# Low-pass kernel on Trainium2: the last layer in 64-row tiles, GpSimd for the low part of y_rest, and a new order of loads and splits

## The chip, the cores and the metric

One Trainium2 chip, all 8 cores, each with the same program on two of the sixteen images; the cores exchange nothing. The metric is the device time of the slowest core in microseconds (us). TensorE is called PE here (PEld is its weight load), VectorE DVE, ScalarE ACT, GpSimd POOL, and SyncE, which issues the transfers of x and out, SP.

## The reference

For x of shape (16, 64, 64, 768) in float32:

```python
xs = jnp.einsum('bhwc,dc->bhwd', x, W1) + b1        # 768 -> 192 channels
xs = jax.nn.gelu(xs, approximate=False)
xs = fft_low(xs)     # per channel: 64x64 FFT, centre 32x32 kept, inverse, abs
xs = jnp.einsum('bhwd,cd->bhwc', xs, W2) + b2       # 192 -> 768 channels
return x + xs
```

## The kernel before, in words

An image is 32 tiles of 128 tokens. Two tiles are a pair (32 pairs A0 to A31 on a core), four tiles are a group (16 groups B0 to B15); tokens of one group and 128 of the 768 output channels are a unit (6 units a group, 96 in all). To keep float32 accuracy every product is made from a rounded high part and a low part (value minus high part): ACT makes the high part, another engine subtracts.

Steps, as `ORDER` (L55) lists them for every engine alike:

- **A** (a pair): ACT and DVE split x into `xhi` and `xlo` (`split_x`, L456 and L583); PE multiplies with W1 (`mm1`, L339) into the banks `ps_h`, alternately by tile; DVE adds b1 and the two halves (`hid_tile`, L587); ACT applies the gelu; DVE makes `hid_lo`; PE filters along one image axis (`filter_w_pair`, L348); ACT stages the result and writes it to `rows` in memory. POOL keeps a running sum for the corner of the filter (L706 to L717) and, in six steps, makes `w2_lo` (L725).
- **Y** (an image): SP reads `rows` back as `cols` (channels 0 to 127) and `cols_rest` (channels 128 to 191, 64 of them, two column halves v in the two halves of the partitions) in four chunks (`read_cols`, L251); PE filters along the other axis (`y_bank`, L371), DVE stores and corrects, ACT takes absolute values.
- **B** (a group): the last layer. For the 128 main channels there are `y_hi` and `y_lo`. For the 64 rest channels `y_rest` holds the high part in 64 partitions and the low part in the other 64, and W2's rest rows stand twice. So a unit is five matmuls of 128 rows by 512 columns: two with `y_rest` (`rest_products`, L389), two with `y_hi` (`hi_products`, L407), one with `y_lo` (`lo_product`, L415), all into one of four banks `ps_o`, unit u in bank u mod 4. The unit may start when unit u-4 was added (L398). DVE adds bank, b2 and x into x (`add_unit`, L647), SP stores halves of a group (`store`, L236). The y of a group is split on ACT (`split_rest` L493, `split_main` L505) and on DVE (`split_rest` L627, `split_main` L634, called from `split_y` L642); there are two slots, so the y of group b waits until group b-2 is through PE (L498, L513).

x lies in 10 slots of a group each. Groups 10 to 15 are loaded into the slots of groups 0 to 5 when those are stored (`reload`, L246), so A20 to A31 need stores of B0 to B5; SP issues in program order and is held by each wait. `LATE_TILES` (tiles 40 to 42) are split in step B3 instead of an A step.

The order is A0 to A17, C0 (corner sums), A18, A19, Y0, B0 to B3, A20, A21, B4, A22, A23, B5, A24 to A31, B6 with F (the last filter), C1, B7 around Y1, then B8 to B15.

## Time and profile before

| | us |
|---|---|
| median of 3 runs (283.05 to 284.26) | 283.37 |
| the profiled execution, its own time | 282.99 |
| its span on the slowest core (core 6) | 281.2 |
| spans of the eight cores | 277.7 to 281.2 |
| PE busy | 269.4 (96%) |
| DVE busy | 232.1 (83%) |
| ACT busy | 133.7 (48%) |
| POOL busy | 56.4 (20%) |

A matmul's record overlaps the next one's, so PE's busy share says only that PE hardly ever rests; what a matmul costs is the distance from its start to the next start. The granted TensorE clock is 0.997 to 1.000 on every core. Times in a timeline are from the start of the span.

### The profile page before, as it was taken

To read this page: it belongs to the slowest core of one execution; us is meant where nothing else is said; L and a number is where in the kernel's file an instruction comes from. 1 tells how busy PE (TensorE), PEld (TensorE's weight loads), DVE (VectorE), ACT (ScalarE), POOL (GpSimd) and SP (SyncE) were. 2 spreads that over 40 slices of the span, in tenths; PEclk is the share of its full clock that TensorE was granted. 3 is DMA by queue.
4 is the path that set the end of the run, shared out by engine and by line. 5 is a ranking of instruction groups with operands and counts; after the bars stand their busy time and mean duration, and the time that the engine had idled before them with its cause. 6 is when DMAs were issued, how large, how long until landed. Compare 5 with 4: busy or idle time off the path is not lost.

```text
span 281.2 us, 4396 instructions; the slowest of 8 cores (277.7 to 281.2 us)
## 1 busy us (share of the span) xinstructions
PE 269.4 (96%) x1559; PEld 242.7 (86%) x1559; DVE 232.1 (83%) x410; ACT 133.7 (48%) x251; POOL 56.4 (20%) x74
## 2 busy tenths in 40 slices
PE   7699999999999899999999999999999999999994
PEld 5598999999999897887989899999889888888882
DVE  3489999999997587988997979996668888888873
ACT  4457766787664583225544537774017522222200
POOL 0005332867435100000221102443100000000000
PEclk9999999999999999999999999999999999999998
DMA  7999999999895400778999978697695276666667
GB/s 172 247 306 288 329 290 256 286 321 220 229 253 144 102 0 22 272 249 293 348 289 309 331 226 328 211 232 181 138 244 202 77 259 225 224 222 228 224 222 228
DMA packets 51557, 64.85 MB, mean 231 GB/s; under 512 B 10832, under 2 KB 47056, under 8 KB 51536
## 3 DMA queue, kind: packets, MB, share of 16 engines
q1 hardware_dynamic: 42832, 58.29, 70.2%
q10 hardware_dynamic: 8704, 6.29, 7.4%
q8 instruction: 12, 0.20, 0.3%
q14 instruction: 9, 0.07, 0.1%
HBM read 33.12 MB, written 31.46 MB: 230 GB/s over the span
## 4 chain that ended last, share of the span: by engine, by line
PE 68%; DVE 14%; DMA 9%; issue 3%; ACT 2%; POOL 1%; SPq 1%; ACTq 0%; DVEq 0%
PE ps_h L325 12%; PE ps_o L404 8%; PE ps_o L412 8%; PE ps_o L405 8%; PE ps_o L413 8%; PE ps_o L386 8%; PE ps_o L420 8%; DVE xlo L585 6%; PE ps_h L326 5%; DMA x<-w1t_dram 3%; DVE hid_lo L606 3%; DMA x<-xt_dram 3%; DMA rows<-filt 2%; DVE hid L596 2%; DVE hid L600 2%
## 5 line engine op out<-in xcount | busy, mean ns | idle before, releaser
L325 PE MATMUL ps_h<-w1s,xhi 128*128 128x384 f32 x360 | 104.4, 358 | 0.2 <-DVE xlo L585 0.2
L326 PE MATMUL ps_h<-w1s,xlo 128*128 128x192 f32 x360 | 90.1, 250 | 0.0
L651 DVE SCALAR_TENSOR_TENSOR x<-ps_o,b_cols,x 128x512 f32<-128x512 f32 x96 | 69.2, 747 | 17.8 <-PE ps_o L420 17.7
L326 PEld LDWEIGHTS ps_h<-w1s,xlo 128*128 128x128 f32 x360 | 68.7, 191 | 0.1
L325 PEld LDWEIGHTS ps_h<-w1s,xhi 128*128 128x128 f32 x360 | 67.5, 188 | 0.9 <-DVE xlo L585 0.8
L585 DVE TENSOR_TENSOR xlo<-x,xhi 128x768 fp32r<-128x768 f32 x60 | 60.4, 1007 | 0.8 <-ACT xhi L466 0.8
L466 ACT ACTIVATE xhi<-x 128x768 fp32r<-128x768 f32 x60 | 49.7, 834 | 18.4 <-PE ps_h L326 9.2
L715 POOL TENSOR_TENSOR diff<-hid 128x192 f32<-128x192 f32 x30 | 21.4, 715 | 117.3 <-ACT hid L474 117.2
L404 PE MATMUL ps_o<-y_rest,w_hi 128*128 128x512 f32 x96 | 38.4, 400 | 0.3 <-DVE x L651 0.3
L412 PE MATMUL ps_o<-y_hi,w_hi 128*128 128x512 f32 x96 | 38.1, 397 | 0.0
L413 PE MATMUL ps_o<-y_hi,w_lo 128*128 128x512 f32 x96 | 38.1, 396 | 0.0
L405 PE MATMUL ps_o<-y_rest,w_lo 128*128 128x512 f32 x96 | 38.0, 396 | 0.0
L420 PE MATMUL ps_o<-y_lo,w_hi 128*128 128x512 f32 x96 | 37.7, 396 | 0.0
L502 ACT ACTIVATE y_rest<-cols_rest 64x256 fp32r<-64x256 f32 x32 | 13.3, 415 | 49.1 <-PE ps_o L420 48.9
L473 ACT ACTIVATE hid_hi<-hid 128x384 fp32r<-128x384 f32 x32 | 16.8, 525 | 36.7 <-DVE hid L600 36.6
L596 DVE TENSOR_TENSOR hid<-ps_h,b_rows 128x192 f32<-128x192 f32 x60 | 21.0, 351 | 6.8 <-PE ps_h L326 6.0
L717 POOL TENSOR_TENSOR corner_acc<-corner_acc,diff 128x192 f32<-128x192 f32 x30 | 24.6, 819 | 2.3
L606 DVE TENSOR_TENSOR hid_lo<-hid,hid_hi 128x384 fp32r<-128x384 f32 x32 | 23.6, 737 | 1.0 <-ACT hid L474 1.0
L404 PEld LDWEIGHTS ps_o<-y_rest,w_hi 128*128 128x128 f32 x96 | 18.1, 188 | 5.0 <-DVE x L651 0.8
L600 DVE TENSOR_TENSOR hid<-ps_h,hid 128x192 f32<-128x192 f32 x60 | 21.1, 352 | 1.1
L412 PEld LDWEIGHTS ps_o<-y_hi,w_hi 128*128 128x128 f32 x96 | 18.1, 188 | 4.6 <-ACT y_hi L515 0.2
L420 PEld LDWEIGHTS ps_o<-y_lo,w_hi 128*128 128x128 f32 x96 | 18.1, 188 | 4.4
(52 smaller groups left out, 296.1 us busy)
## 6 DMA issues: line engine op xcount, KB each, us to landing
out_dram<-x SPq DMA_DIRECT2D x30, 768.0 KB, 5.2
x<-xt_dram SPq DMA_DIRECT2D x29, 768.0 KB, 8.0
rows<-filt ACTq DMA_DIRECT2D x32, 192.0 KB, 6.9
cols<-rows SPq DMA_DIRECT2D x16, 256.0 KB, 8.0
cols_rest<-rows SPq DMA_DIRECT2D x16, 128.0 KB, 7.2
x<-xt_dram SPq DMA_DIRECT2D x8, 192.0 KB, 7.4
out_dram<-x SPq DMA_DIRECT2D x6, 256.0 KB, 3.0
x<-xt_dram SPq DMA_DIRECT2D x2, 384.0 KB, 6.9
```

The costliest lines, as they stand in the source:

```text
L325: nc.tensor.matmul(h[:, 0:2 * D], hi, w1s[:, k, :], start=k == 0, stop=False)
L326: return nc.tensor.matmul(h[:, D:2 * D], lo, w1s[:, k, 0:D], start=False, stop=k == KC - 1)
L404: nc.tensor.matmul(o[:], w2_hi[:, 1, c], both, start=True, stop=False)
L405: nc.tensor.matmul(o[:], w2_lo[:, 1, c], both, start=False, stop=False)
L412: nc.tensor.matmul(o[:], w2_hi[:, 0, c], hi, start=False, stop=False)
L413: nc.tensor.matmul(o[:], w2_lo[:, 0, c], hi, start=False, stop=False)
L420: nc.tensor.matmul(o[:], w2_hi[:, 0, c], lo, start=False, stop=True).then_inc(s_o, 1)
L466: nc.scalar.activation(xhi[:, t % X_TILES, :, :], x_tile(t), ACT.Copy).then_inc(s_xhi, 1)
L585: nc.vector.tensor_tensor(xlo[:, t % X_TILES, :, :], x_tile(t), xhi[:, t % X_TILES, :, :].bitcast(F32), ALU.subtract).then_inc(s_xlo, 1)
L600: nc.vector.tensor_tensor(h, bank[:, 0:D], h, ALU.add).then_inc(s_pre, 1)
L606: nc.vector.tensor_tensor(hid_lo[:, a % 2, :, :], hid[:, a % 2, :, :], hid_hi[:, a % 2, :, :].bitcast(F32), ALU.subtract).then_inc(s_hlo, 1)
L651: nc.vector.scalar_tensor_tensor(x_unit, ps_o[u % O_BANKS][:].rearrange("p (t n) -> p t n", t=GTILES), b2_cols[:, k:k + 1], x_unit, ALU.ad ...
```

## The change

In pairs of units (p = u // 2) 2 to 11 and 24 to 45 (`ROW_PAIRS`) the last layer is made of matmuls of 64 rows. One uses the lower 64 partitions, its neighbour the upper 64, each for another unit and bank. `y_rest` has the high part of both column halves in its lower partitions and the low part in its upper ones; a new tile `y_upper` has the high part in the upper partitions. A pair is nine steps of two such matmuls (five in the first half, four in the second, where the units change sides) in place of ten matmuls of 128 rows. Pairs go in quartets: first half of p, first half of p+1, second half of p, second half of p+1. Units of pairs 0 to 11 and 24 to 47 rotate over six banks (`ps_o` and, while no A step uses them, `ps_h`).

ACT's `split_rest` has four activations in place of two; the subtraction for `y_rest` moves from DVE to POOL for all groups but 0 and 8; POOL's corner sum is made in place. `reload` loads half a slot ahead of the next group's two stores and the other half after them. Splits of tiles 40 to 48 move, the DVE's `y_lo` of some groups comes ahead of the group's adds, chunk 2 of `cols` is read after load 18 rather than 19, and the last group is stored in five pieces rather than six.

```diff
+ROW_PAIRS = ((2, 12), (24, 46))
+PAIR_BANKED = ((0, 12), (24, 48))
+PAIRS_OF_FIRST = 12
+LAST_STORES = ((0, 2), (2, 3), (3, 4), (4, 5), (5, 6))
+LATE_AFTER = {(LATE_STEP, 1): LATE_TILES[:2], (LATE_STEP, KC - 1): LATE_TILES[2:], (LATE_STEP + 1, KC - 1): [LATE_TILE + 6]}
+DELAYED = {LATE_TILE // 2: [LATE_TILE + 3], LATE_TILE // 2 + 1: [LATE_TILE + 4, LATE_TILE + 5], LATE_TILE // 2 + 2: [LATE_TILE + 7, LATE_TILE + 8]}
-BLOCKS_FIRST = (0, 2, 3)
+BLOCKS_FIRST = (0, 1, 2)
+SPLIT_FIRST = (2, 8, 10, 12, 14)
-COLS_AFTER = {12: 0, 16: 1}
+COLS_AFTER = {12: 0, 16: 1, 18: 2}
...
+        def o_bank(u):
+            if within(u // 2, PAIR_BANKED):
+                turn = u // 2 + 2 * (u // 2 < PAIRS_OF_FIRST)
+                return (ps_o + ps_h)[2 * (turn % 3) + u % 2]
+            return ps_o[u % O_BANKS]
...
-            def reload(g):
+            def reload(g, pair):
                 sp.wait_ge(s_out[g % X_SLOTS], 2 * 16)
-                load(2 * g)
-                load(2 * g + 1)
+                load(2 * g + pair)
...
             for b in range(1, ALL_GROUPS - X_SLOTS):
+                reload(X_SLOTS + b - 1, 0)
                 store(b, 0, HALF)
-                reload(X_SLOTS + b - 1)
                 store(b, HALF, KC)
+                reload(X_SLOTS + b - 1, 1)
...
+            def wait_for_banks(u):
+                p = u // 2
+                if p == 0:
+                    pe.wait_ge(s_pre, LATE_TILE)
...
+                elif p == 25:
+                    pe.wait_ge(s_add, UNITS_BEFORE_Y + 2)
...
+                else:
+                    pe.wait_ge(s_add, 2 * (p - 3) + 2)
+            def row_products(u, upper):
+                b, k = divmod(u, KC)
+                own, c = slice(DR * upper, DR * (upper + 1)), slice(k * P, (k + 1) * P)
...
+                steps = [(w2_hi[own, 1, c], rest), (w2_hi[own, 0, c], hi), (w2_lo[own, 0, c], hi), (w2_hi[own, 0, c], lo)]
+                if u % 2 == 0 and not upper:
+                    steps.insert(1, (w2_lo[own, 1, c], rest))
...
+            def row_half(p, second):
+                b, k = divmod(2 * p, KC)
+                units = (2 * p + 1, 2 * p) if second else (2 * p, 2 * p + 1)
+                if second:
+                    for half in s_row:
+                        pe.wait_ge(half, row_pairs_up_to(p))
...
+                count = HALF + 1 if second else HALF + 2
+                for step in range(count):
...
+                    for upper in range(2):
+                        w, y = row_products(units[upper], upper)[step]
+                        ins = nc.tensor.matmul(o_bank(units[upper])[:], w, y, start=step == 0 and not second, stop=step == count - 1 and second,
+                                               tile_position=(DR * upper, 0))
+                        if step == count - 1:
+                            ins.then_inc(s_o if second else s_row[upper], 1)
+            def row_quartet(p):
+                row_half(p, False)
+                row_half(p + 1, False)
+                row_half(p, True)
+                row_half(p + 1, True)
...
-                for v in range(2):
-                    own = slice(v * DR, (v + 1) * DR)
-                    ins = nc.scalar.activation(y_rest[own, b % 2, :, :, v, :], y_of(cols_rest, g)[own], ACT.Abs)
-                ins.then_inc(s_yrest_hi, 1)
+                lower, upper = slice(0, DR), slice(DR, P)
+                nc.scalar.activation(y_rest[lower, b % 2, :, :, 0, :], y_of(cols_rest, g)[lower], ACT.Abs)
+                nc.scalar.activation(y_upper[upper, b % 2, :, :, 1, :], y_of(cols_rest, g)[upper], ACT.Abs).then_inc(s_yrest_hi, 1)
+                nc.scalar.activation(y_rest[lower, b % 2, :, :, 1, :], y_of(cols_rest, g)[upper], ACT.Abs)
+                nc.scalar.activation(y_upper[upper, b % 2, :, :, 0, :], y_of(cols_rest, g)[lower], ACT.Abs).then_inc(s_yrest_hi, 1)
...
+            def split_rest(b, pairs):
+                pool.wait_ge(s_acc, pairs)
+                for v in range(2):
+                    own = slice(v * DR, (v + 1) * DR)
+                    pool.wait_ge(s_yrest_hi, 2 * b + 1 + v)
...
+                    nc.gpsimd.tensor_tensor(y_rest[DR:P, b % 2, :, :, v, :], y_of(cols_rest, b % GROUPS)[own],
+                                            (y_rest, y_upper)[v][own, b % 2, :, :, v, :].bitcast(F32), ALU.subtract).then_inc(s_yrest, 1)
```

## Rows read from the trace of the kernel before

**Rows 1.** The page's first part: busy time, share of the span, instructions of each engine.

```profile
PE 269.4 (96%) x1559; PEld 242.7 (86%) x1559; DVE 232.1 (83%) x410; ACT 133.7 (48%) x251; POOL 56.4 (20%) x74
```

**Rows 2.** Busy time by stage: window, length, engines (count), PE clock, DMA share, GB/s.

```profile
103.60:132.40 28.80, 28.47 (x121) 22.36 (x120) 24.16 (x40) 11.11 (x22) 0.00 (x0) 1.00 0.59 195
132.40:194.90 62.50, 62.06 (x386) 58.70 (x385) 56.70 (x105) 33.58 (x62) 16.47 (x22) 1.00 0.92 276
207.60:218.20 10.60, 10.60 (x96) 10.60 (x95) 8.92 (x14) 6.72 (x12) 0.00 (x0) 1.00 0.70 235
218.20:277.10 58.90, 58.85 (x253) 47.03 (x251) 47.08 (x76) 12.52 (x27) 0.00 (x0) 1.00 0.61 215
```

**Rows 3.** Timeline of PE inside B9: start, length, what.

```profile
225.82 0.39 PE L412 MATMUL ps_o<-y_hi,w_hi 128*128 128x512 f32 x1
...
228.16 0.39 PE L412 MATMUL ps_o<-y_hi,w_hi 128*128 128x512 f32 x1
```

**Rows 4.** Timeline of PE's weight loads in the same stretch.

```profile
225.82 0.19 PEld L413 LDWEIGHTS ps_o<-y_hi,w_lo 128*128 128x128 f32 x1
```

**Rows 5.** Groups by line and form: busy us, mean ns of one, idle before.

```profile
L651 DVE SCALAR_TENSOR_TENSOR x<-ps_o,b_cols,x 128x512 f32<-128x512 f32 x96 | 69.2, 747 | 17.8 <-PE ps_o L420 17.7
L631 DVE TENSOR_TENSOR y_rest<-cols_rest,y_rest 64x256 fp32r<-64x256 f32 x32 | 13.7, 429 | 1.0
L502 ACT ACTIVATE y_rest<-cols_rest 64x256 fp32r<-64x256 f32 x32 | 13.3, 415 | 49.1 <-PE ps_o L420 48.9
L639 DVE TENSOR_TENSOR y_lo<-cols,y_hi 128x512 fp32r<-128x512 f32 x14 | 9.7, 692 | 0.4
L515 ACT ACTIVATE y_hi<-cols 128x512 fp32r<-128x512 f32 x14 | 8.8, 632 | 0.3
L725 POOL TENSOR_TENSOR w_lo<-x,w_hi 128x256 fp32r<-128x256 f32 x6 | 7.3, 1214 | 0.0
```

**Rows 6.** Timeline of PE in B0.

```profile
106.58 0.40 PE L420 MATMUL ps_o<-y_lo,w_hi 128*128 128x512 f32 x1
...
109.40 0.39 PE L420 MATMUL ps_o<-y_lo,w_hi 128*128 128x512 f32 x1
110.12 0.50 PE L404 MATMUL ps_o<-y_rest,w_hi 128*128 128x512 f32 x1 [0.33 <-DVE x L651]
```

**Rows 7.** Timeline of DVE in B0.

```profile
107.02 0.75 DVE L651 SCALAR_TENSOR_TENSOR x<-ps_o,b_cols,x 128x512 f32<-128x512 f32 x1 [0.94 <-PE ps_o L420]
107.81 0.87 DVE L631 TENSOR_TENSOR y_rest<-cols_rest,y_rest 64x256 fp32r<-64x256 f32 x2
...
109.32 2.06 DVE L651 SCALAR_TENSOR_TENSOR x<-ps_o,b_cols,x 128x512 f32<-128x512 f32 x3
```

**Rows 8.** Timeline of PE in A26.

```profile
173.72 0.25 PE L326 MATMUL ps_h<-w1s,xlo 128*128 128x192 f32 x1
174.40 0.44 PE L357 MATMUL ps_f<-hid_hi,fw_hi 128*128 128x384 f32 x1 [0.43 <-DVE hid_lo L606]
```

**Rows 9.** Timeline of DVE ahead of that.

```profile
172.31 1.16 DVE L631 TENSOR_TENSOR y_rest<-cols_rest,y_rest 64x256 fp32r<-64x256 f32 x2
```

**Rows 10.** Timeline of PE at the start of B8.

```profile
220.66 0.39 PE L404 MATMUL ps_o<-y_rest,w_hi 128*128 128x512 f32 x1
```

**Rows 11.** Timeline of DVE there: the adds of units 46, 47 and 48.

```profile
220.83 2.06 DVE L651 SCALAR_TENSOR_TENSOR x<-ps_o,b_cols,x 128x512 f32<-128x512 f32 x3
```

**Rows 12.** Timeline of SP's issues (L233 loads x, L239 stores).

```profile
118.47 1.33 SPq L233 DMA_DIRECT2D x<-xt_dram  x2
...
130.68 0.81 SPq L233 DMA_DIRECT2D x<-xt_dram  x2
...
175.51 0.81 SPq L233 DMA_DIRECT2D x<-xt_dram  x2
```

**Rows 13.** The chain that ended last, ahead of Y0: start, length, what.

```profile
88.22 4.34 DMA cols_rest<-rows
```

**Rows 14.** Waits of PE: us in total, times, longest.

```profile
PE ps_o L386 <- DMA cols_rest<-rows: 1.5, 1, 1.5
```

More of the change, by code:

```diff
@@ L200, in lowpass_kernel @@
         s_yrest = sem("y_rest_ready")
+        s_yrest_y = sem("y_rest_of_first_group_ready")
         s_o = sem("out_unit_done")
+        s_row = [sem(f"{half}_row_products_done") for half in ("lower", "upper")]
         s_add = sem("out_unit_added")
@@ L219, in y_bank_of, with within, row_pairs_up_to @@
             return (cols_rest if rest else cols)[:, 4 * m:4 * (m + 1), :], int(rest)
+        def within(p, ranges):
+            return any(first <= p < end for first, end in ranges)
+        def row_pairs_up_to(p):
+            return sum(min(p + 1, end) - first for first, end in ROW_PAIRS if p >= first)
+        def o_bank(u):
[3 more added lines that the diff above has]
+            return ps_o[u % O_BANKS]
         def y_parts(b):
@@ L308, in _ @@
                 store_group(b)
-            for k in range(KC):
-                store(ALL_GROUPS - 1, k, k + 1)
+            for first, end in LAST_STORES:
+                store(ALL_GROUPS - 1, first, end)
             for s in range(X_SLOTS):
-                stores = sum(KC if b == ALL_GROUPS - 1 else 2 for b in range(s, ALL_GROUPS, X_SLOTS))
+                stores = sum(len(LAST_STORES) if b == ALL_GROUPS - 1 else 2 for b in range(s, ALL_GROUPS, X_SLOTS))
                 sp.wait_ge(s_out[s], 16 * stores)
@@ new lines, in row_products @@
+            def row_products(u, upper):
+                b, k = divmod(u, KC)
+                own, c = slice(DR * upper, DR * (upper + 1)), slice(k * P, (k + 1) * P)
+                rest = y_rest[own, b % 2, :, :, :, :].rearrange("p t w v n -> p (t w v n)")
+                hi, lo = (part[own, b % 2, :, :, :].rearrange("p t w n -> p (t w n)") for part in (y_hi, y_lo))
+                steps = [(w2_hi[own, 1, c], rest), (w2_hi[own, 0, c], hi), (w2_lo[own, 0, c], hi), (w2_hi[own, 0, c], lo)]
+                if u % 2 == 0 and not upper:
+                    steps.insert(1, (w2_lo[own, 1, c], rest))
+                if u % 2 == 1 and upper:
+                    steps.insert(1, (w2_lo[own, 1, c], y_upper[own, b % 2, :, :, :, :].rearrange("p t w v n -> p (t w v n)")))
+                return steps
@@ new lines, in row_half @@
+            def row_half(p, second):
[4 more added lines that the diff above has]
+                        pe.wait_ge(half, row_pairs_up_to(p))
+                if not second:
+                    wait_for_banks(2 * p)
+                    if k == 0:
+                        pe.wait_ge(s_yrest_hi, 2 * (b + 1))
+                        wait_for_rest(b)
+                count = HALF + 1 if second else HALF + 2
+                for step in range(count):
+                    if not second and k == 0 and step == 2:
+                        pe.wait_ge(s_yhi, y_parts_before(b + 1))
+                    if not second and k == 0 and step == count - 1:
+                        pe.wait_ge(s_ylo, y_parts_before(b + 1))
+                    for upper in range(2):
[4 more added lines that the diff above has]
+                            ins.then_inc(s_o if second else s_row[upper], 1)
@@ L448, in _ @@
                     for k in range(*blocks):
+                        p = (KC * n + k) // 2
+                        if within(p, ROW_PAIRS):
+                            if p % 2 == 0 and k % 2 == 0:
+                                row_quartet(p)
+                            continue
                         if k not in early:
@@ L679, in _ @@
                         hid_lo_pair(n)
-                    if n - 1 in REST_IN_A:
-                        for v in range(2):
-                            split_rest(REST_IN_A[n - 1], v)
                     if n - 1 in MAIN_IN_A:
@@ L697, in _, with corner_pair @@
                             hid_lo_pair(LO_IN_B[n])
-                        if k == min(n, 1) and n in SPLIT_IN_B:
-                            split_y(SPLIT_IN_B[n])
-                        if k >= HALF and n == LATE_STEP:
-                            split_x(LATE_TILES[k - HALF])
+                        if k == min(n, 1) and n in SPLIT_IN_B and n not in SPLIT_FIRST and n != LATE_STEP:
+                            split_main(SPLIT_IN_B[n])
+                        for t in LATE_AFTER.get((n, k), ()):
+                            split_x(t)
+                        if n == LATE_STEP and k == 3:
+                            split_main(SPLIT_IN_B[n])
         @block.gpsimd
         def _(pool):
-            for a in range(ALL_PAIRS):
+            def corner_pair(a, rests):
                 pool.wait_ge(s_gelu, a + 1)
+                if rests:
+                    pool.wait_ge(s_yrest, 2 * rests)
                 i, q = divmod(a, PAIRS)
```

98 lines of the change are left out of this document (69 added, 29 removed).

## The prediction, made before the changed kernel ran

> **What bounds the kernel now.** I read the page's first part, then the busy time by stage, then PE's timeline. PE is busy 96% of the span [rows 1], and in the last eight groups 58.85 of 58.90 us [rows 2]. Since matmul records overlap, busy is not the price: in B9 ten matmuls start between 225.82 and 228.16 [rows 3], so one costs 0.234 us, though its record lasts 0.39. A unit is five, 1.17 us, and 48 units are 56 us of that stage's 58.9. DVE works 47 of the 58.9 us there, ACT 12.5, the DMA engines 0.61 [rows 2]. So the last layer is bound by how many matmul slots PE has to run; what another engine gains there is worth nothing by itself. The rest of PE's timeline has few holes: 0.49 us in B0 (109.40 to 110.12, less a slot) [rows 6], 0.59 in A26 (173.72 to 174.40, less the 0.09 that a 192-column matmul takes) [rows 8], and 1.5 ahead of Y0, for cols_rest [rows 14].
>
> **The change, part by part.**
>
> *Row tiles.* 32 pairs (2 to 11, 24 to 45) go from ten slots to nine steps. If a step of two 64-row matmuls costs what one slot of 128 rows costs, that is 32 x 0.234 = 7.5 us less. No row shows a step. Its lower bound is the slot, 0.234: the same 512 columns stream. Its upper bound is two slots, 0.468, both matmuls one after the other. What could lie between is the weight loads, two per step. A load starts at its predecessor's matmul (225.82 in both) [rows 3, 4], so it runs under it on the same rows. Its rate is seen in Y1, where 96 short matmuls with 95 loads of their own take 10.60 us, 0.110 each [rows 2]. Two loads are 0.22, under 0.234. I take 0.234, as that stage is the nearest row; but the cover is only 0.014 a step, and the gain is gone at 0.260 (0.234 x 10/9).
>
> *Turning the array to row tiles and back.* Four times (into and out of each stretch). Between nothing and a matmul's drain, 0.39 - 0.234 = 0.16 [rows 3]; I take the drain, +0.65. The Trainium skill (TensorEngine Tiling, Key Properties) says that a change of tiling mode drains the engine; by that the upper end holds, and no row here shows a change.
>
> *Handing banks back.* A quartet (18 steps, 4.22 us) starts its second first half 5 steps (1.17 us) in, and that needs the adds of the first pair of the quartet before. That pair's last matmul starts 5 steps before the quartet ends. An add starts 0.44 after the matmul that it waits for (106.58 to 107.02) [rows 6, 7], the next one 0.66 after it (three in 2.06) [rows 7], and one lasts 0.75 [rows 5]. So the banks are free at -1.17 + 0.44 + 0.66 + 0.75 = +0.68, 0.49 early. DVE's load in a quartet is four adds at 0.66 to 0.75 and two thirds of a y_lo of 0.69 [rows 5], 3.1 to 3.5 of 4.22, so it keeps up. Collisions with POOL eat into the 0.49: a DVE y_rest pair took 0.87 in B0, where POOL rested, and 1.16 in A25 [rows 7, 9]. +0.4 over the 16 quartets, between 0 and 16 x 0.1.
>
> *First quartet of B8.* Pair 25 needs units 46 and 47 added. DVE adds them from 220.83 on and has done both at 220.83 + 0.66 + 0.75 = 222.24 [rows 11]; the first quartet starts at 220.66 [rows 10] and wants them at 221.83. +0.4.
>
> *The chain to y.* ACT makes four y_rest activations of 0.415 and a y_hi of 0.632 [rows 5], 2.3 us a group in place of 1.5; from there DVE's y_lo ends at 3.0. They start when group b-2 is through, and the y is wanted one quartet (4.2) or more later, so 1.2 us cover them. POOL's two subtractions: no row has them. The nearest, w_lo of 128x256, takes 1.21 [rows 5]; DVE does the same subtraction in 0.43, the lower end; twice 1.21 is the upper, for the runs of four elements. Two at 1.21 after ACT's first pair (0.83) end at 3.3, covered as well. POOL has no other work in B8 to B15 [rows 2]. Cost nothing; without that cover, see the third rival.
>
> *B0, A26.* DVE's two y_rest and one y_lo stood between adds 0 and 1; now only the y_lo does, and six banks rotate, so the hole of 0.49 goes [rows 6, 7]. The hole in A26 stood behind DVE's two y_rest of group 7 (172.31, 1.16) [rows 9], which POOL takes: -0.59 [rows 8]. Late next in B0 is POOL's y_rest of group 1, wanted 1.2 us after units 0 to 3. -1.0 together, bounds 0 and -1.2.
>
> *Loads and stores.* SP blocks on the stores of group b-1, then loads. Before, each round was 11 to 12 us (118.47, 130.68, to 175.51) [rows 12], in a stretch whose DMA engines are busy 0.92 [rows 2]. Now the half load goes first, but behind it the two stores of the next group wait in SP's queue too. The same bytes move, and the last loads have some 3 us less time: group 15's were issued at 175.51 [rows 12] for A30, which begins some two A steps of 4 us ahead of 194.90, the end of that stage [rows 2]; 11.5 us for transfer and split become 8.5. The late tiles' splits move within DVE's and ACT's queues; adds of units 20 to 23 queue behind two of them, and no matmul waits for those adds soon. Nothing, bounds -1 and +2.
>
> *Chunk 2 ahead of load 19.* Y0 waits 1.5 us for cols_rest, whose read took 4.34 [rows 13, 14]; an earlier chunk 2 empties the queue ahead of it, a later load 19 (tiles 38, 39) holds the splits and the gelu behind it on ACT. Nothing, bounds -1 and +1.5.
>
> *The rest* (POOL's in-place sum, five last stores) lies off PE's path: POOL has 56 us of work in all [rows 1], and the last unit is added and stored as before.
>
> Sum: -7.5 + 0.65 + 0.4 + 0.4 - 1.0 = -7.05. The profiled execution took 282.99, so it comes to 275.9; the median of the runs shown stands 0.4 above it, so 276.3.
>
> **Rivals.**
>
> *Weight loads come out of cover (slower).* Place: every step of the 32 pairs. If a tile's load must wait for its own matmul, a step is 0.234 + 0.110 = 0.344 and a pair 3.10 in place of 2.34: 32 x 0.76 = +24, and +0.45 from the other terms: 308. It decides from 0.260 a step. For: the cover is 0.014 and nothing shows two loads in a step. Against: a load under a matmul of the same rows is in every unit of the trace [rows 3, 4]. 0.07. The Trainium skill (TensorE: Matmul & The Clock Gate, Part 3, The mechanism) has such a rule: a load overlaps a running matmul only when it is for other rows. The rows speak against it as it stands, as loads and matmuls there have all 128 rows in common.
>
> *The two matmuls run one after the other*, so the tiles don't do what the change says: 18 x 0.234 a pair, +60 us, 343. Nothing in the rows speaks for it. 0.02.
>
> *POOL's y_rest late (slower).* Place: the first step of a quartet with a new group. The y of an even group is released 0.94 us before a quartet ends and is wanted one quartet later; less 0.44 and ACT's 0.83, 3.9 us remain for two subtractions. It decides from 1.95 us each. At the upper end, 2.43, PE waits 1.0 us at some ten groups: +10, 286. For: POOL's price for 64 partitions in runs of four is unseen. Against: 1.21 for 256 elements [rows 5] would have to grow by 60%. 0.05.
>
> *The gain goes into the handover (same).* DVE's queue, with POOL in its way, returns banks 0.2 us late in every pair: of 7.5 there remain 1.1, less the 0.45 of the other terms: 282.7. The slack of 0.49 speaks against it. 0.05.
>
> *Loads late in the middle.* Groups 14 and 15 land as before while PE comes 3 us sooner: +2 to +3, 279. DMA engines at 0.92 [rows 2] speak for it, the earlier half load against. 0.11.
>
> **The numbers.** Forecast (274 to 278) 0.70, loads late 0.11, handover 0.05, loads out of cover 0.07, POOL late 0.05, one after the other 0.02. About 0.5%, 1.4 us, is what a measurement of this kernel can tell from no change: faster 0.70 + 0.11 = 0.81, same 0.05, slower 0.14. The range leaves out the three slow cases (0.14) and some 0.05 below: low 273.8, where both bounds on loads and chunk 2 fall well, high 282.0, so that late loads and a partly lost step are in.
>
> **What would show it.** Right: two 64-row matmuls start almost together and the next two 0.23 to 0.24 us later; B9 to B15 in about 50 us; no hole in A26; DVE without y_rest but for groups 0 and 8; PE's waits in quartets 0 to 0.1. Wrong: steps of 0.26 or more; PE's first step of a quartet waiting for POOL; first halves waiting for DVE's adds; xhi waiting for x in A28 to A31.

## The result and the profile after

The changed kernel takes 289.75 us, the median of six runs (287.83 to 291.02), beside 283.8 for the kernel before on the same chip (283.05 to 284.72). The ratio is 1.0203, 95% interval 1.0163 to 1.0243: **slower by about 2%**, where 276.3 was forecast. All ratios, and the times of the experiments below, leave out executions in a slower state of the chip (mostly one die at a lower granted clock), and a ratio can differ a little from that of two medians. The profiled execution took 289.86 us; its spans are 280.2 to 288.0 us and its mean granted clocks 0.980 to 0.992, where before all were 0.997 or more.

The page's first part, to be read against [rows 1]:

```profile
span 288.0 us, 5000 instructions; the slowest of 8 cores (280.2 to 288.0 us)
PE 268.8 (93%) x1815; PEld 241.8 (84%) x1815; DVE 219.5 (76%) x382; ACT 147.4 (51%) x283; POOL 76.0 (26%) x102
```

PE has more matmuls, is busy as long, and the span is 6.8 us longer: the time went into rest, not into work. Where it rests, the busy time by stage tells (columns as in [rows 2]; the first window, the last A steps ahead of Y0, has no row ahead of the prediction):

```profile
81.00:96.30 15.30, 11.93 (x61) 11.47 (x60) 7.81 (x19) 5.01 (x10) 2.97 (x5) 0.78 0.60 158
107.30:134.00 26.70, 26.67 (x205) 21.16 (x203) 20.40 (x32) 13.06 (x28) 5.86 (x8) 1.00 0.57 161
134.00:204.00 70.00, 63.75 (x382) 59.48 (x380) 54.80 (x99) 38.13 (x71) 21.25 (x28) 0.98 0.97 264
228.10:283.00 54.90, 54.33 (x429) 42.59 (x427) 40.33 (x62) 18.35 (x41) 10.26 (x14) 1.00 0.63 225
```

Against [rows 2] both stretches of the last layer are shorter (26.7 for 28.8, 54.9 for 58.9). The eight groups with A steps between are longer (70.0 for 62.5), and the end of the first A steps has 3.4 us of rest and a clock of 0.78. Cut at PE's own instructions, median over the eight cores:

| stage | before | after |
|---|---|---|
| third filter pair to Y0 | 64.7 | 69.9 |
| B0 to B3 | 28.96 | 26.20 |
| A20 to the last A step | 61.9 | 67.2 |
| to Y1's start | 13.13 | 13.13 |
| B8 to B15 | 58.57 | 54.16 |
| PE's end to the last store | 4.12 | 5.46 |

Gains of 2.8 and 4.4 stand against losses of 5.2, 5.3 and 1.35: 4.7 us of loss in the stages listed (the start and the Y steps are not). The span of a middle core is 5.9 longer (279.1 before, 285.0 after); that of the slowest, which sets the time, 6.8.

**The last layer does what was forecast.** Timeline of PE at the start of B8 (for the pace of [rows 3] and the start in [rows 10]):

```profile
230.31 0.39 PE L462 MATMUL ps_o<-y_lo,w_hi 128*128 128x512 f32 x1
230.63 0.50 PE L515 MATMUL ps_o<-y_rest,w_hi 64*128 64x512 f32 x2
230.97 0.39 PE L515 MATMUL ps_o<-y_rest,w_lo 64*128 64x512 f32 x1
230.98 0.39 PE L515 MATMUL ps_o<-y_upper,w_lo 64*128 64x512 f32 x1
231.21 0.40 PE L515 MATMUL ps_o<-y_hi,w_hi 64*128 64x512 f32 x2
...
231.68 0.40 PE L515 MATMUL ps_o<-y_lo,w_hi 64*128 64x512 f32 x2
232.18 0.50 PE L515 MATMUL ps_o<-y_rest,w_hi 64*128 64x512 f32 x2
```

Two 64-row matmuls start 10 ns apart (230.97, 230.98) and the next two 0.23 later, the slot of [rows 3]. The step into tiles takes 0.32 and its successor 0.34, where 0.234 is the pace: 0.19 for the turn. The 0.50 from 231.68 to 232.18 holds 0.27 of pair 25's wait for the adds of units 46 and 47.

**The end of the first A steps.** Timelines of PE, then DVE, then ACT, in A17 and A18:

```profile
86.14 0.25 PE L357 MATMUL ps_h<-w1s,xlo 128*128 128x192 f32 x1
89.51 0.69 PE L390 MATMUL ps_f<-hid_hi,fw_hi 128*128 128x384 f32 x1 [3.11 <-DVE hid_lo L721]
89.99 0.52 PE L391 MATMUL ps_f<-hid_hi,fw_lo 128*128 128x384 f32 x1
...
91.11 0.57 PE L356 MATMUL ps_h<-w1s,xhi 128*128 128x384 f32 x1
91.48 0.36 PE L357 MATMUL ps_h<-w1s,xlo 128*128 128x192 f32 x1
```

```profile
86.91 0.96 DVE L700 TENSOR_TENSOR xlo<-x,xhi 128x768 fp32r<-128x768 f32 x1 [3.41 <-ACT xhi L575]
...
88.58 0.88 DVE L721 TENSOR_TENSOR hid_lo<-hid,hid_hi 128x384 fp32r<-128x384 f32 x1
```

```profile
86.03 0.84 ACT L575 ACTIVATE xhi<-x 128x768 fp32r<-128x768 f32 x1 [4.11 <-DMA x<-xt_dram]
86.78 0.51 ACT L582 ACTIVATE hid_hi<-hid 128x384 fp32r<-128x384 f32 x1
```

Read from the last fence up. ACT waits 4.11 us for load 19 and only then makes the hid_hi of an older tile that stands behind it in its queue. From that DVE makes hid_lo, and on that PE's filter pair waits 3.1 us. The work behind the hole then runs at half pace: a step of products that starts 0.28 apart at the full clock (85.86 to 86.14) takes 0.53 (90.95 to 91.48), until 95.7. The granted clock there is 0.50, the lower of TensorE's two levels, 1.2 in place of 2.4 GHz (columns as in [rows 2]; the clock is the third from the end):

```profile
89.00:95.60 6.60, 6.09 (x22) 6.09 (x23) 3.30 (x8) 1.31 (x3) 1.23 (x3) 0.50 0.65 161
```

So Y0 starts at 96.95, though what it waits for had landed at 91.39. Why load 19 is late stands in SP's timeline of issues (here and below, a length is the time that SP takes to issue, not that of the transfer):

```profile
72.23 1.20 SPq L290 DMA_DIRECT2D cols_rest<-rows  x2
73.48 1.26 SPq L290 DMA_DIRECT2D cols<-rows  x2
74.78 3.63 SPq L262 DMA_DIRECT2D x<-xt_dram  x1
...
121.71 0.33 SPq L262 DMA_DIRECT2D x<-xt_dram  x1
122.09 1.77 SPq L268 DMA_DIRECT2D out_dram<-x  x2
123.91 10.55 SPq L262 DMA_DIRECT2D x<-xt_dram  x2
134.50 1.39 SPq L268 DMA_DIRECT2D out_dram<-x  x2
```

Load 19 goes out 3.7 us behind load 18 (71.07 to 74.78), where before 0.38 lay between them. SP first waits 0.8 us for the filter's results (0.1 to 2.8 over the eight cores) and then takes 2.5 us to issue chunk 2's four reads. Load 19 lands at 86.01. Before, it went out at 72.26 and landed at 82.42.

**The rounds of loads.** In the same fence, against [rows 12], half a load goes first, then two stores, then the other half. The first halves are issued at 121.71, 134.13, 147.04, 159.05, 172.01 and 185.74, a round of 12.8 us where [rows 12] give 11.4, both on the slowest core; the median of the eight cores is 12.4, before 11.4. The second half, behind the stores, takes 12.5 to 14.3 us from issue to landing (7.2 to 9.1 before). ACT's splits wait for it. Its waits for x, in us, times and longest, are 33.1 us in all (before 9.1), and 24.2 of them lie from A20 on (before 5.4):

```profile
ACT xhi L575 <- DMA x<-xt_dram: 33.1, 13, 5.0
```

The DMA engines are not full at a turn, as the busy time by single microsecond shows across the landing of a group's stores at 147.03 (last two columns: DMA share and GB/s):

```profile
146.00:147.00 1.00, 1.00 (x6) 0.77 (x6) 0.75 (x1) 0.95 (x3) 0.91 (x2) 1.00 1.02 417
147.00:148.00 1.00, 1.00 (x6) 0.81 (x5) 0.45 (x1) 0.52 (x1) 0.86 (x2) 1.00 0.90 343
148.00:149.00 1.00, 1.00 (x6) 0.82 (x5) 1.00 (x3) 0.27 (x1) 0.84 (x1) 1.00 0.65 83
149.00:150.00 1.00, 1.00 (x6) 0.81 (x5) 1.00 (x3) 1.00 (x2) 0.00 (x0) 1.00 0.56 66
```

417 GB/s fall to 66 to 83 for two microseconds once the stores have landed. The kernel before has a dip at a turn as well, of one microsecond (129 GB/s, share 0.57, from 154 to 155). The loads arrive late enough for a second hole, 187.32 to 190.78, with the granted clock at 0.50 behind it until 194.7.

**POOL's price**, which no row of before had (groups by form; columns as in [rows 5]):

```profile
L847 POOL TENSOR_TENSOR y_rest<-cols_rest,y_upper 64x256 fp32r<-64x256 f32 x14 | 11.4, 813 | 2.0
L847 POOL TENSOR_TENSOR y_rest<-cols_rest,y_rest 64x256 fp32r<-64x256 f32 x14 | 10.2, 731 | 78.5 <-ACT y_upper L611 54.8 <-issue 23.5
```

0.73 and 0.81 us, inside the bounds of 0.43 and 2.43; PE never waits for it.

### The profile page after: what moved, and what is told of

It reads as the page before. It is cut to its first block, busy times and chain, and to the rows that moved or that the text cites. A ratio compares the mean times of both kernels' runs of the same rounds, so it can differ in the third digit from the quotient of the medians.

```text
span 288.0 us, 5000 instructions; the slowest of 8 cores (280.2 to 288.0 us)
## 1 busy us (share of the span) xinstructions
PE 268.8 (93%) x1815; PEld 241.8 (84%) x1815; DVE 219.5 (76%) x382; ACT 147.4 (51%) x283; POOL 76.0 (26%) x102
## 4 chain that ended last, share of the span: by engine, by line
PE 61%; DMA 24%; DVE 5%; SPq 4%; issue 2%; ACT 2%; DVEq 0%; ACTq 0%
PE ps_h L356 15%; PE ps_o L515 14%; DMA x<-xt_dram 12%; DMA out_dram<-x 12%; PE ps_h L515 7%; PE ps_h L357 7%; PE ps_o L419 6%; DVE x L761 2%; PE ps_f L390 2%; PE ps_f L392 1%; SPq L298 1%; PE ps_f L391 1%; PE ps_o L446 1%; PE ps_o L455 1%; PE ps_o L447 1%
## 5 line engine op out<-in xcount | busy, mean ns | idle before, releaser
L356 PEld LDWEIGHTS ps_h<-w1s,xhi 128*128 128x128 f32 x360 | 69.9, 194 | 4.5 <-DVE xlo L700 4.2
L575 ACT ACTIVATE xhi<-x 128x768 fp32r<-128x768 f32 x60 | 49.8, 835 | 35.2 <-DMA x<-xt_dram 33.1
L761 DVE SCALAR_TENSOR_TENSOR x<-ps_o,b_cols,x 128x512 f32<-128x512 f32 x72 | 50.7, 744 | 11.4 <-PE ps_o L515 6.8
L828 POOL TENSOR_TENSOR corner_acc<-corner_acc,hid 128x192 f32<-128x192 f32 x30 | 20.8, 695 | 91.0 <-ACT hid L583 91.0
L847 POOL TENSOR_TENSOR y_rest<-cols_rest,y_rest 64x256 fp32r<-64x256 f32 x14 | 10.2, 731 | 78.5 <-ACT y_upper L611 54.8
L830 POOL TENSOR_TENSOR corner_acc<-corner_acc,hid 128x192 f32<-128x192 f32 x30 | 24.0, 801 | 2.4
L761 DVE SCALAR_TENSOR_TENSOR x<-ps_h,b_cols,x 128x512 f32<-128x512 f32 x24 | 17.0, 744 | 7.9 <-PE ps_h L515 6.0
L390 PE MATMUL ps_f<-hid_hi,fw_hi 128*128 128x384 f32 x32 | 12.2, 382 | 7.6 <-DVE hid_lo L721 7.6
L515 PE MATMUL ps_o<-y_rest,w_hi 64*128 64x512 f32 x88 | 17.8, 400 | 0.1
L515 PE MATMUL ps_o<-y_hi,w_lo 64*128 64x512 f32 x88 | 17.5, 393 | 0.0
L515 PE MATMUL ps_o<-y_lo,w_hi 64*128 64x512 f32 x88 | 17.5, 393 | 0.0
L515 PE MATMUL ps_o<-y_hi,w_hi 64*128 64x512 f32 x88 | 17.5, 393 | 0.0
L754 DVE TENSOR_TENSOR y_lo<-cols,y_hi 128x512 fp32r<-128x512 f32 (+2 forms) x20 | 11.8, 592 | 6.9 <-ACT y_hi L625 5.3
```

Source lines behind the costliest of these rows:

```text
L356: nc.tensor.matmul(h[:, 0:2 * D], hi, w1s[:, k, :], start=k == 0, stop=False)
L390: nc.tensor.matmul(ps_f[a % 2][:, 0:2 * D], fw_hi[:], hi, start=True, stop=False)
L515: ins = nc.tensor.matmul(o_bank(units[upper])[:], w, y, start=step == 0 and not second, stop=step == count - 1 and second, tile_position=( ...
L575: nc.scalar.activation(xhi[:, t % X_TILES, :, :], x_tile(t), ACT.Copy).then_inc(s_xhi, 1)
L761: nc.vector.scalar_tensor_tensor(x_unit, o_bank(u)[:].rearrange("p (t n) -> p t n", t=GTILES), b2_cols[:, k:k + 1], x_unit, ALU.add, ALU.a ...
L828: nc.gpsimd.tensor_tensor(corner_acc[:, 0:D], corner_acc[:, 0:D], hid[:, a % 2, 0, :], ALU.add).then_inc(s_half, 1)
```

## The experiments

The runs were made on three chips, each with the kernel before beside them: it took 284.2 us beside runs 1 to 4, 286.9 beside runs 5 to 8 and, on the same chip, 286.8 beside run 12, and 287.4 on the third chip beside runs 9 to 11. So ratios carry from one chip to another, times less. Where the slowest core hides what an edit did, the stage table's cuts are given over all eight cores. Diffs show the lines that matter; `...` marks what is left out.

**1. The change with the old order of loads and stores.**

```diff
             for b in range(1, ALL_GROUPS - X_SLOTS):
-                reload(X_SLOTS + b - 1, 0)
                 store(b, 0, HALF)
+                reload(X_SLOTS + b - 1, 0)
-                store(b, HALF, KC)
                 reload(X_SLOTS + b - 1, 1)
+                store(b, HALF, KC)
```

> The changed kernel with one thing undone: both halves of a freed slot are loaded between the next group's two stores again. Theory L (the new order leaves the transfer queues short at each turn, so a round lengthens from 11.4 to 12.8 us and groups 13 to 15 come late): rounds of 11 to 11.5 us, the holes of A20 to A31 (1.3, 0.6, 1.2, 0.2, 0.5 and 3.4 us) mostly gone with the stretch at half clock behind the last, so 8 to 9 us less than the changed kernel, near 281 us. Rival T (the transfers are saturated and the faster last layer just asks earlier): rounds and holes as in the changed kernel, within 1 us of 289.8.

Measured: 284.4, ratio to before 0.9994 (0.9957 to 1.003). A20 to the last A step takes 62.8 to 63.8 us on seven cores (66.9 on the eighth) in place of 65.5 to 70.3: the order of loads costs about 4 there. The time was expected at 281; the miss is that the rounds took 11.6 us (median of the eight cores; 12.1 on the slowest), not 11 to 11.5, and that the first stage, with chunk 2 still early, is 65.8 to 71.8.

**2. The change with chunk 2 at its old place.**

```diff
-COLS_AFTER = {12: 0, 16: 1, 18: 2}
+COLS_AFTER = {12: 0, 16: 1}
```

> The changed kernel with one thing undone: chunk 2 of cols is read after load 19 again. Theory C (load 19 behind the read landed 3.6 us later, tile 38's split held the gelu of pair 17, PE stood 3.3 us and then ran A18 and A19 at half clock): that hole and the half clock ahead of Y0 go, Y0 starts near 92.7 in place of 96.3, 3 to 4 us less, near 286 us. Rival: Y0 waits for the rows in memory anyway, under 1 us.

Measured: 284.7, ratio 1.0017 (0.9972 to 1.0062): below the changed kernel by 1.8%, some 5 us, on the theory's side and a little more than the 3 to 4 expected. The hole in A18 is gone on all cores and the first stage is 64.1 to 67.7; A20 on stays at 65.4 to 69.8.

**3. Both undone:** the edits of 1 and 2 together.

> Both undone: old load order and old place of chunk 2, row tiles and POOL's share kept. If the two transfers' orders are the whole miss: 12 us less than the changed kernel, 277 to 278 us, close to the forecast on record (276.3). If the row tiles or POOL cost something that the holes hid: 280 us or more.

Measured: 279.3, ratio **0.9831** (0.9766 to 0.9897), 1.3 us above the range expected. Stages: 64.1 to 67.1, 26.2, 62.4 to 63.4, 54.16, and 5.5 after PE. The issues on SP's queue:

```profile
120.39 0.81 SPq L262 DMA_DIRECT2D x<-xt_dram  x2
121.24 2.49 SPq L268 DMA_DIRECT2D out_dram<-x  x2
131.17 0.81 SPq L262 DMA_DIRECT2D x<-xt_dram  x2
```

The rounds are 10.9 us over the whole (to 175.10; median of the eight cores 11.0), shorter than before's 11.4, so it is no lack of transfer rate that made them 12.8. By the ratios, undoing the order of loads alone takes 2.1% (5.9 us) off the changed kernel, undoing the place of chunk 2 alone 1.9% (5.3), and both 3.7% (10.6): the two losses nearly add up.

**4. Run 3 without the 64-row tiles**, all pairs in matmuls of 128 rows.

```diff
-ROW_PAIRS = ((2, 12), (24, 46))
+ROW_PAIRS = ()
```

> As the one before, but with no pair in row tiles (five matmuls of 128 rows for every unit, six banks kept). If a step costs a slot, 32 x 0.234 = 7.5 us less about 0.3 for turning the array: 7 us above the one before, 284 to 285 us. If the tiles bring less than their slots, under 5 us above it.

Measured: 283.9, ratio 0.9983 (0.9939 to 1.0028). The time is the 284 expected, but it lies 4.6 us above run 3 and not 7, which the expectation's other branch (under 5) has. B0 to B3 take 28.25 (26.20 with tiles), B8 to B15 58.57 (54.16), the end 4.11 (5.5), A20 on 61.8 on seven cores. The tiles are thus worth 2.06 + 4.41 = 6.5 us on PE; 1.35 of it goes back at the end and 0.6 to 1.6 in the middle, which leaves about the 4.6 of the times.

**5 and 6. The kernel before, with only the new order of loads, and with only chunk 2 early.**

```diff
+                reload(X_SLOTS + b - 1, 0)
                 store(b, 0, HALF)
-                reload(X_SLOTS + b - 1)
                 store(b, HALF, KC)
+                reload(X_SLOTS + b - 1, 1)
...
```

> The kernel before with one thing added: the change's order of loads (half a slot ahead of the next group's two stores, the other half behind them). Theory L (the order itself lengthens a round, whatever PE does): rounds of 12.5 to 13 us in place of 11.4, group 15 some 7 us later, holes in A24 to A31, the stretch from A20 to the end of A31 at 64 to 69 us in place of 61.9, 286 to 291 us. Rival (the order only hurts a faster last layer): 61.9 us there, no change within 1 us.

```diff
-COLS_AFTER = {12: 0, 16: 1}
+COLS_AFTER = {12: 0, 16: 1, 18: 2}
```

> The kernel before with one thing added: chunk 2 of cols read ahead of load 19. Theory C (load 19 lands 3 to 4 us later whatever follows): a hole of 2.5 to 3.5 us in A18, half clock behind it, Y0 3 to 5 us later, 287 to 288 us. Rival (POOL's in-place corner sum made the hole in the changed kernel): no change within 1 us.

Measured: 290.1, ratio 1.0093 (1.0046 to 1.014), and 290.9, ratio 1.0118 (1.0053 to 1.0182). Each order slows the kernel before by about 1%, so neither loss needs the row tiles. With the loads alone, A20 on takes 65.4 to 66.4 on six cores and 62.0 and 62.6 on two; with chunk 2 alone the first stage is 68.1 to 73.9, where runs 5, 7 and 8 on the same chip, with chunk 2 late, have 64.1 to 70.2. The hole of the changed kernel stands there too, on all eight cores, and on seven of them the slow steps behind it (timeline of PE in the kernel before with chunk 2 early):

```profile
87.81 0.25 PE L326 MATMUL ps_h<-w1s,xlo 128*128 128x192 f32 x1
91.60 0.69 PE L357 MATMUL ps_f<-hid_hi,fw_hi 128*128 128x384 f32 x1 [3.54 <-DVE hid_lo L606]
...
93.21 0.57 PE L325 MATMUL ps_h<-w1s,xhi 128*128 128x384 f32 x1
```

**7. Run 3 with y_rest's low part on DVE again.**

```diff
+                    if n - 1 in REST_IN_A:
+                        for v in range(2):
+                            split_rest(REST_IN_A[n - 1], v)
...
-                            split_main(SPLIT_IN_B[n])
+                            split_y(SPLIT_IN_B[n])
...
-                    if n in REST_IN_A:
-                        split_rest(REST_IN_A[n], pairs)
-                        rests += 1
...
```

> The third run (both transfer orders undone, row tiles kept) with the low part of y_rest made by DVE again instead of POOL. If DVE is near its limit beside row tiles (four adds, y_lo and now 0.57 of y_rest in a quartet of 4.2 us): handovers of banks come late and each of B0 to B3 and B8 to B15 grows, B8 to B15 from 54.2 to 55.5 us or more. If it had room, as the prediction's 3.1 to 3.5 of 4.2 says: under 0.5 us in either stretch, within 1 us in all.

Measured: 283.1, ratio 0.986 (0.9782 to 0.9937), not told apart from run 3 by the time. B0 to B3 take 26.58, 0.39 longer, B8 to B15 the same 54.16: POOL's work is worth 0.4 us in the first four groups and nothing in the last eight. In the middle it is worth about 1.1: from the start of the matmul ahead to the start behind, the hole ahead of A21 takes 1.51 us (1.02 in run 3), that in A26 1.16 (0.58).

**8. Run 3 with before's splits of the late tiles, and group 14 stored in three stores of two units.** (The kernels before and after store it in two halves. The run also makes the y_lo of group 4 behind the second unit's add in B3, not the fourth's; that line is left out.)

```diff
-LATE_AFTER = {(LATE_STEP, 1): LATE_TILES[:2], (LATE_STEP, KC - 1): LATE_TILES[2:], (LATE_STEP + 1, KC - 1): [LATE_TILE + 6]}
-DELAYED = {LATE_TILE // 2: [LATE_TILE + 3], LATE_TILE // 2 + 1: [LATE_TILE + 4, LATE_TILE + 5], LATE_TILE // 2 + 2: [LATE_TILE + 7, LATE_TILE + 8]}
+LATE_AFTER = {(LATE_STEP, HALF + n): [LATE_TILE + n] for n in range(3)}
+DELAYED = {}
...
-            for b in range(7, ALL_GROUPS - 1):
+            for b in range(7, ALL_GROUPS - 2):
                 store_group(b)
+            for first in range(0, KC, 2):
+                store(ALL_GROUPS - 2, first, first + 2)
...
```

> The third run with two more things changed, which fall in separate stretches. First, tiles 40 to 48 are split where the kernel before splits them: if the split of tile 42 behind the last add of B3 makes the hole of 0.4 to 1.1 us ahead of A21, the stretch from A20 to the end of A31 goes from 62.4 to 63.4 back to 61.9 us; if not, it stays. Second, group 14 is stored in three pairs of units: if the stores queue up at the end because a quartet finishes four units together, the tail behind PE's last matmul goes from 5.5 to about 4.7 us; if the transfers are at their limit there, it stays. Both right: 277.5 to 278.5 us.

Measured: 284.7, ratio 0.989 (0.983 to 0.995), so the gain of 1 to 2 us on run 3 that was expected did not come. The end falls to 4.82, and A20 on to 61.9 to 62.2 on four cores (62.8 to 66.7 on the others). But B0 to B3 with the turn to A20 take 27.72, 1.5 longer. On all eight cores that is one wait, ahead of A20's first product (timeline of PE on core 3; the matmul before it starts at 126.69):

```profile
128.54 0.45 PE L358 MATMUL ps_h<-w1s,xhi 128*128 128x384 f32 x1 [1.46 <-DVE xlo L697]
```

DVE makes the xlo of tile 40 here only behind the fourth unit's add (127.54, 0.95 long), the changed kernel behind the second's. So the new place of the splits saves 1.5 us in front of A20. The wait behind it, ahead of A21, hangs on the y_lo of group 4, as run 9 shows.

**9. Run 3 with group 14 stored as in run 8, and y_lo of group 4 behind the hidden tile of A20.**

```diff
+                    if n == LATE_TILE // 2:
+                        split_main(LATE_STEP + 1)
...
-                        if n == LATE_STEP and k == 3:
-                            split_main(SPLIT_IN_B[n])
...
```

> Edit: the kernel after with both old orders of loads (old load against stores, chunk 2 at its old place, as in the run with both undone), and besides group 14 stored in three pairs of tiles as before instead of two quartets and a pair, and y's split of group 4 moved on VectorE from ahead of the hidden tile of step A20 to behind it. If the tail's 1.35 us are last stores that finish together, the tail comes back from 5.5 to about 4.8 us; if the wait ahead of A21 is VectorE's y_lo of tile 4, the stretch from the end of B0 to B3 to the end of the A steps goes from 62.4-63.4 to 61.9-62.5. Together about 1 to 1.3 us below the run with both undone: some 278.3 us against a before of 284.3 (ratio about 0.979). Rival: what is late at A21 are the late splits of tile 42, so the stretch stays at 62.4-63.4 and the ratio at 0.981-0.983.

Measured: 281.8 beside 287.4, ratio 0.9839 (0.9756 to 0.9922), where 0.979 was expected; the time can't tell it from run 3. (The expectation says "as before" of three stores; before has two.) The stages can tell: the end is 4.8 to 5.1, B0 to B3 keep 26.2, and A20 on takes 62.2, 62.3 and 62.75 on the three cores that wait least for x. In run 3 a wait stood there, as PE's and DVE's timelines ahead of A21 show:

```profile
134.20 0.34 PE L392 MATMUL ps_f<-hid_lo,fw_hi 128*128 128x384 f32 x1
135.22 0.41 PE L356 MATMUL ps_h<-w1s,xhi 128*128 128x384 f32 x1 [0.69 <-DVE hid L715]
```

```profile
131.55 0.68 DVE L754 TENSOR_TENSOR y_lo<-cols,y_hi 128x512 fp32r<-128x512 f32 x1
132.15 1.40 DVE L761 SCALAR_TENSOR_TENSOR x<-ps_o,b_cols,x 128x512 f32<-128x512 f32 x2
...
134.33 0.35 DVE L711 TENSOR_TENSOR hid<-ps_h,b_rows 128x192 f32<-128x192 f32 x1
```

DVE's y_lo of 0.68 stands ahead of the hidden tile that PE waits for. The start of A21 comes 1.02 after the matmul ahead of it; with y_lo moved back it comes 0.42 after. So on five cores; on three it is still 0.87 to 0.94, and run 3 has 0.58 to 1.28 over its eight. Run 4, with the same order of y_lo but no tiles, has no such wait on any core, so the order costs this only beside the tiles.

**10. The change with 12 matmuls on zeros ahead of the filter pair of A18.** They add work and leave nothing out.

```diff
+FILLERS = 12
...
+                if a == PAIRS + 1:
+                    pe.wait_ge(s_fs, a - 1)
+                    pe.wait_ge(s_corner, 1)
+                    on_zeros(FILLERS)
                 pe.wait_ge(s_hlo, a + 1)
                 if a >= 2:
                     pe.wait_ge(s_fs, a - 1)
-                if a == PAIRS + 1:
-                    pe.wait_ge(s_corner, 1)
```

> Edit: the kernel after as it is, with 12 matmuls on a tile of zeros put on TensorE ahead of the filter pair that waits for hid_lo in A18, which keep TensorE at work for some 2.8 us of its 3.28 us hole at 86.14. Theory: the half clock from 89.5 to 95.7 us follows from the hole, so A18 and A19 run at 2.4 GHz, the start of Y0 comes some 3 us earlier (first stage 68.2-74.5 goes to 65.5-71), the hole itself stays in VectorE's times; the whole some 3 us below the kernel after, about 286.5. Rival: the clock falls for another reason (the program's place, the other cores), and nothing but noise changes: 289-290, the steps behind the hole at 1.2 GHz as before.

Measured: 291.5 beside 287.4, ratio 1.0149 (1.0051 to 1.0247). The edit missed its aim: the corner's copy, for which these matmuls wait, comes late in the same hole, so they stood behind it, and the time expected was missed with that. But it shows something (timeline of PE on core 2):

```profile
91.18 5.46 PE L353 MATMUL ps_f<-y_hi 128*128 128x512 f32 x12 [2.65 <-DVE corner L732]
...
97.61 0.36 PE L357 MATMUL ps_h<-w1s,xhi 128*128 128x384 f32 x1
...
97.89 0.36 PE L357 MATMUL ps_h<-w1s,xhi 128*128 128x384 f32 x1
```

Now the 12 matmuls bear the slow clock, 5.46 us on cores 2 and 4 (3.0 to 4.6 on the others; at the full clock 2.95, see run 12), and A18's products behind them are back at 0.28 a step.

**11. Run 3 with both halves of the load ahead of both stores.**

```diff
-                store(b, 0, HALF)
                 reload(X_SLOTS + b - 1, 0)
                 reload(X_SLOTS + b - 1, 1)
+                store(b, 0, HALF)
                 store(b, HALF, KC)
```

> Edit: the run with both orders undone (279.5), but at each turn of a slot both halves of its load are issued ahead of both stores (load, load, store, store), where there they stand as load, store, load, store in the old order. Theory: what costs the kernel after its rounds is that the load's second half is queued behind a store, and nothing else is in flight when that store is waited for; with both loads ahead the load lands sooner but the stores land later, and the next turn waits for those stores: rounds of 12.5 to 13.5 us in place of 11.0, the stretch of A20 on at 66 us or more, 283 or more. Rival: only the late second half hurts, so rounds are 11 us or less, the stretch 62 to 63.5, and the time 278 to 280.

(The expectation misnames the old order: it is store, load, load, store.) Measured: 292.0 beside 287.4, ratio 1.0184 (1.0119 to 1.025): the theory's side. SP's issues:

```profile
124.34 0.81 SPq L262 DMA_DIRECT2D x<-xt_dram  x2
125.20 3.27 SPq L268 DMA_DIRECT2D out_dram<-x  x2
139.18 0.81 SPq L262 DMA_DIRECT2D x<-xt_dram  x2
```

The round is 13.2 us on the slowest core (to 190.26), though no half of a load stands behind a store. So a late second half isn't what makes the round. Cores and chips differ, so medians of eight cores on one chip are to be compared: on this one rounds of 12.0 us in run 9's old order, 12.6 in run 10's new one, 13.0 here, and A20 on 64.4, 69.6 and 70.7. (On the chip of runs 1 to 4 the old order has rounds of 11.0 and 11.6, the new one 12.4.)

**12. Run 10's 12 matmuls with no wait, into a bank that is idle until Y0.**

```diff
+FILLERS = 12
...
-            def on_zeros(times):
+            def on_zeros(times, bank=ps_f[1]):
...
+                if a == PAIRS + 1:
+                    on_zeros(FILLERS, ps_o[Y_FIRST % O_BANKS])
                 pe.wait_ge(s_hlo, a + 1)
```

> Edit: the kernel after, with 12 matmuls on zeros on TensorE ahead of the filter pair of A18 once more, but with no wait in front of them and into a PSUM bank that is idle until Y0, so that they run inside the hole at 86.14 (the first try waited for the corner's copy and so stood behind the hole: its 12 matmuls took 5.46 us in place of some 2.6, and A18 and A19 behind them ran at 2.4 GHz). Theory, that the half clock follows a stall and is charged to whatever work stands behind it: the hole as TensorE sees it falls from 2.7-3.9 to 0.2-1.3 us, the steps of A18 and A19 behind it run at 2.4 GHz, Y0 starts 2 to 3 us earlier than in the kernel after on cores where the half clock was seen (87 us and less of the 90 us and more), the whole 287 against a before of 284. Rival, that the place in the program decides: the steps of A18 and A19 run at 1.2 GHz although TensorE was at work ahead of them, and Y0 starts as in the kernel after.

Measured: 289.6 beside 286.8, ratio 1.011 (1.0066 to 1.0154), where the change alone has 1.0203. Timeline of PE on core 4:

```profile
88.04 0.25 PE L358 MATMUL ps_h<-w1s,xlo 128*128 128x192 f32 x1
88.12 2.95 PE L353 MATMUL ps_o<-y_hi 128*128 128x512 f32 x12
92.55 0.44 PE L393 MATMUL ps_f<-hid_hi,fw_hi 128*128 128x384 f32 x1 [1.47 <-DVE hid_lo L724]
...
93.44 0.36 PE L357 MATMUL ps_h<-w1s,xhi 128*128 128x384 f32 x1
...
93.72 0.36 PE L357 MATMUL ps_h<-w1s,xhi 128*128 128x384 f32 x1
```

PE's rest there is 1.74 us at most (1.47 here) in place of 2.2 to 4.4, and A18 and A19 run at the full clock, on all eight cores: 0.28 a step. The whole is what the theory expected (287 against 284 is 1.0106). From load 19's landing to Y0 it takes 8.1 us (median of the eight cores), in the changed kernel 9.7. The expectation of an earlier Y0 (2 to 3 us) holds by that distance, at 1.6, and not by the start itself: Y0 starts at 93.1 to 98.4, as late as in the changed kernel, since load 19 landed later in this run (median 87.5, not 86.0).

## Why the prediction was wrong

**Row tiles, turning, first quartet: right.** -7.5 + 0.65 + 0.4 + 0.4 = -6.05 was the sum of the four terms; runs 3 and 4 put it at -6.5. A step costs the slot of 0.234: the two weight loads of a step stay under its matmuls, so the rival at 308 fell. Turning cost 0.19 into the tiles (both times), 0.10 out of them behind B3 and 0.19 in B15, some 0.7 in all, where 0.16 each way was taken. The Trainium skill (TensorEngine Tiling, Key Properties) says that a change of tiling mode drains the engine; these steps agree. Pair 25's wait is 0.27, or 0.37 with the slower step behind it, where 0.4 was taken, and the quartets' waits for banks, also taken at 0.4, don't show. So measured, the terms give -7.5 + 0.7 + 0.4 = -6.4.

**POOL and the y chain: right.** 0.73 to 0.81 us an operation, hidden. Run 7 gives DVE's relief 0.4 in B0 to B3, the hole of [rows 6]; run 4, with all of the change but the tiles and the two orders, has 0.7 there.

**A26: wrong by 0.5.** The hole didn't go. In run 3 it is 0.49 still; DVE now does group 7's y_lo (0.69) there, where [rows 9] had y_rest. POOL's relief did come (with y_rest back on DVE, in run 7, the hole is 1.07), and the y_lo moved there took it back: an engine that is full ahead of a due time gives back only what nothing else moves into. The same y_lo-first order, beside the tiles, made a new hole of 0.4 to 1.1 ahead of A21, which I costed at nothing ("no matmul waits for those adds soon"): the hidden tile of A20 stood behind them.

**"Loads and stores: nothing, bounds -1 and +2": wrong in size and in kind, about +4 to +6** (4 to 5 in the stage from A20 on, 5.9 in the time). I counted bytes and issue times, and saw the stores behind the half load only as a later second half. Runs 1, 3, 5 and 11 show that the order by itself changes the round. The cause is read from what remains in flight behind the store on which the next turn waits. In the old order that is a store of the next group (in run 3 the awaited store lands at 131.15, the next one at 133.05). In the new order half a load remains (the store lands at 134.11, the half load at 136.73), and with both loads first nothing does (139.16). From 2 us before to 3 us behind a turn the engines move, over five turns and eight cores, 262 GB/s in run 3, 235 in the changed kernel and 158 in run 11 (251 before): the order of the rounds. So each turn has a trough, the deeper the less is left in flight; that a deeper queue would fill it was not tried. The prediction's own sign, xhi waiting for x late in the A steps, came (4.91 us at 188.0). The rounds also differ from chip to chip and core to core, so a round of one core proves little; the stage's eight cores carry this point.

**"Chunk 2 ahead of load 19: nothing, bounds -1 and +1.5": wrong, about +5 in the first stage.** The step named "a later load 19 holds the splits and the gelu behind it on ACT", and then priced it by the 1.5 that Y0 waits for cols_rest. It had to be priced by load 19's own slack: SP takes 2.5 us to issue chunk 2's four reads and first waits 0.1 to 2.8 us for the filter's results, and load 19 lands 3.6 later. From its landing to the filter pair the chain takes 3.5 (86.01 to 89.51); before, there were 4.15 (82.42 to 86.57), so the slack was 0.65 (0.6 to 3.3 over the cores).

**What neither term had: the clock.** Behind these holes PE ran at a granted clock of 0.50, which is 1.2 GHz (88.9 to 95.7 and 191.3 to 194.7). That comes on top of their price: in the changed kernel from A18's filter pair to Y0 it takes 6.2 to 7.4 us, where run 3 takes 4.5 on the cores that don't wait for cols_rest. Runs 10 and 12 show that this follows PE's rest, not the place in the program: work put behind the hole bears it, work put inside removes it. The length of a rest alone does not settle it: one of 1.68 us was followed by the lower clock (run 11, core 0), one of 3.19 was not (run 6, core 7). The Trainium skill (TensorE: Matmul & The Clock Gate, Part 1, HAM oscillation) has the same of a kernel whose waits for transfers let the clock fall and whose next work starts slow; the granted 0.78 of 81.0 to 96.3 agrees.

**"Five last stores ... off PE's path": wrong, +1.35.** PE ends earlier, but the end after PE grows from 4.12 to 5.46. Quartets finish their four units close together, so the stores of group 14 and of the first units of group 15 go out just ahead of the last one, which then takes 3.70 us to land instead of 2.58. Group 14 in three stores of two units, in place of two of three, takes back about 0.65 (runs 8, 9).

**The sum.** With the two orders undone the tiles' gain comes through: -2.8 - 4.4 + 1.35 + 1.0 = -4.85, and run 3 measures 279.3 against 284.2. Of the miss of 13.5 us, 10.6 are the two orders with their holes and clock, 1.35 the end, and 1.6 the stretch from A20 on (+1.0 where -0.6 was forecast for A26); the tiles and B0 gave some 0.75 more than forecast, and some 0.7 stays open. The rival "loads late in the middle" (279, 0.11) had the right place for one of the two losses, at about half of the price, and looked at groups 14 and 15 alone. Nothing carried the case in which the two orders are by themselves the loss: their bounds, +3.5 together, were set from issue times and not from what waits behind a queue.

## What to carry to other kernels

A DMA order is to be read by what is still in flight when the awaited transfer ends, and a wait put into a queue by the slack of everything behind it on that queue; "the same bytes" prices neither. A wait of TensorE of a few us can have a second price behind it, the lower clock, so the upper bound of a stall is above the stall itself (1.7 to 2.9 us more in the changed kernel). When a change bundles one term of known gain with reorderings at "nothing", undo the reorderings one by one first: here run 3 beats both kernels, at 0.983.
